# Attention scores from two float32r parts in half-height array tiles, in place of three bfloat16 parts

### What is the reference?

```python
def _L0_attn_ref(x, q_w, k_w, v_w, o_w):            # x is the layer-normed input
    q, k, v = (proj(q_w), proj(k_w), proj(v_w))     # 16 heads of 16
    scores = jnp.einsum('bhid,bhjd->bhij', q, k) / math.sqrt(HEAD_DIM)
    distance = jnp.abs(pos[None, :] - pos[:, None]).astype(jnp.float32)
    scores = scores + -distance * slopes[:, None, None]
    scores = jnp.where(pos[None, :] <= pos[:, None], scores, -jnp.inf)
    attn = jax.nn.softmax(scores, axis=-1)
    out = jnp.einsum('bhij,bhjd->bhid', attn, v)
    return out.transpose(0, 2, 1, 3).reshape(b, l, D_MODEL) @ o_w

x = x + _L0_attn_ref(_layernorm(x), ...)
x = x + _L0_ffn_ref(_layernorm(x), ...)   # each token through one of 8 experts, 256 -> 1024 -> 256
```

### Which lines change?

q and k are now cut into two float32 parts: a bit mask keeps the high bits of the value, and the rest is the second part. A head's contraction has three products of parts (48 rows), 2 rows for the bias and 2 for the maximum: 50 or 52 rows in place of 99 or 102. The parts are read by TensorE as float32r. Even heads lie on partitions 0 to 51, odd heads on partitions 64 to 115, and the two heads of a pair are issued one behind the other. In diagonal steps the mask products of a pair come after both score products. PSUM of a projection is free once ScalarE has copied it. The buffers have the same size as before, but lie at the front of the arena, so that the expert weights come in another order.

```diff
-KS, KE = 99, 102
-QPART = (0, 0, 0, 1, 1, 2)
-KPART = (0, 1, 2, 0, 1, 0)
+KS, KE = 50, 52
+HALF_ROWS = 64
+HIGH_BITS = -4096
+QPART = (0, 0, 1)
+KPART = (0, 1, 0)
...
-        qk_dram = nc.dram_tensor("qk_parts", [2, 3, B * D, L], BF16).ap()
+        qk_dram = nc.dram_tensor("qk_parts", [2, 2, B * D, L], F32).ap()
...
             def load_group(n, u):
-                for r, (a, c) in enumerate(zip(QPART, KPART)):
-                    rows = slice(16 * r, 16 * r + 16)
-                    q_src = qk_dram[0, a, bass.ds(n * 64, 64), :]
-                    sp.dma_start(q_aug[u][rows], q_src.rearrange("(h d) (f t) -> d f h t", h=HG, f=2)
-                                 ).then_inc(aug_in[u], 16)
...
+                for odd in range(2):
+                    base = HALF_ROWS * odd
+                    for r, (a, c) in enumerate(zip(QPART, KPART)):
+                        rows = slice(base + 16 * r, base + 16 * r + 16)
+                        q_src = qk_dram[0, a, n * 64:n * 64 + 64, :].rearrange("(h o d) t -> o d h t", h=2, o=2)
+                        sp.dma_start(q_rows[u][rows], q_src[odd].rearrange("d h (f t) -> d f h t", f=2)
+                                     ).then_inc(aug_in[u], 16)
...
             # GpSimd, per projection
-                    pool.tensor_tensor(parts[:, f, i, 2 * HALF:], resid[:, i % 2], parts[:, f, i, HALF:2 * HALF],
+                    pool.tensor_tensor(parts[:, f, i, HALF:], parts[:, f, i, HALF:], parts[:, f, i, 0:HALF],
                                        ALU.subtract).then_inc(part3_s, 1)
...
             # VectorE, per projection
-                    dve.scalar_tensor_tensor(out=resid[:, i % 2], in0=ps[:, 2 + i, :],
-                                             scalar=HD ** -0.5 if i < 2 else 1.0, in1=p1,
-                                             op0=ALU.mult, op1=ALU.subtract).then_inc(resid_s, 1)
-                    dve.wait_ge(resid_s, k)
-                    dve.tensor_copy(parts[:, f, i, HALF:2 * HALF], resid[:, i % 2]).then_inc(part2_s, 1)
+                    dve.tensor_scalar(parts[:, f, i, 0:HALF].bitcast(I32), parts[:, f, i, HALF:].bitcast(I32), HIGH_BITS,
+                                      None, ALU.bitwise_and).then_inc(part2_s, 1)
...
             # TensorE, score chunk
+                rows = slice(HALF_ROWS * (h % 2), HALF_ROWS * (h % 2) + KS)
                 pe.matmul(ps[:, score_bank(n, s, h), 0:chunk_cols(s)],
-                          q_aug[u][0:KS, t // 4, h, (t % 4) * P:(t % 4 + 1) * P],
-                          k_aug[u][0:KS, h, c * HALF:c * HALF + chunk_cols(s)],
+                          q_aug[u][rows, t // 4, h // 2, (t % 4) * P:(t % 4 + 1) * P],
+                          k_aug[u][rows, h // 2, c * HALF:c * HALF + chunk_cols(s)],
                           start=True, stop=True).then_inc(s_ready, 1)
...
             # TensorE, chunk of the projections
-                    after(pe, resid_s, 8 * b + 4 * f + i - 3)
+                    after(pe, part1_s, 8 * b + 4 * f + i - 3)
...
             # TensorE, exp scores
                 for h in (2 * p, 2 * p + 1):
-                    mm = pe.matmul(ps[:, h, c:], k_aug[u][0:KE, h, kt * P:(kt + 1) * P],
-                                   q_aug[u][0:KE, half, h, c:], start=True, stop=s not in DIAG)
-                    if s in DIAG:
-
+                    rows = slice(HALF_ROWS * (h % 2), HALF_ROWS * (h % 2) + KE)
+                    mm = pe.matmul(ps[:, h, c:], k_aug[u][rows, h // 2, kt * P:(kt + 1) * P],
+                                   q_aug[u][rows, half, h // 2, c:], start=True, stop=s not in DIAG)
+                if s in DIAG:
+                    for h in (2 * p, 2 * p + 1):
                         mm = pe.matmul(ps[:, h, c:c + P], identB[:, :], laterB[:, :], start=False, stop=True)
                 mm.then_inc(st_ready, 1)
```

More of the change, by code:

```diff
@@ L52 @@
 F32, BF16, I32 = mybir.dt.float32, mybir.dt.bfloat16, mybir.dt.int32
+F32R = mybir.dt.float32r
 AX = mybir.AxisListType.X
@@ L191, in layer_kernel @@
     with ctx:
-        qk_dram = nc.dram_tensor("qk_parts", [2, 3, B * D, L], BF16).ap()
+        qk_dram = nc.dram_tensor("qk_parts", [2, 2, B * D, L], F32).ap()
+        alibi_dram = nc.dram_tensor("alibi_rows", [G, 2, 2, 2, L], F32).ap()
+        ones_dram = nc.dram_tensor("one_rows", [2, 2 * L], F32).ap()
         pk_dram = nc.dram_tensor("packed_tokens", [TOK, PK], F32).ap()
@@ L215, in layer_kernel @@
         mx = sb("mx", [P, 4, HG, TC], F32)
-        nm = sb("nm", [P, 2, HG * TC], F32)
-        mparts = sb("mparts", [P, 3, HG * TC], BF16)
-        mrows = sb("mrows", [3 * HG * TC, 2, P], BF16)
+        nm = sb("nm", [P, 3, 2, HG // 2 * TC], F32)
+        mparts = sb("mparts", [P, 2, 2, HG // 2 * TC], F32)
+        mrows = sb("mrows", [2 * HG * TC, 2, P], F32)
         cumB = sb("cumB", [P, 2, E], BF16)
@@ L241, in layer_kernel @@
         ARENA = 44040
+        AUG = HG * L
+        with nc.sbuf_tensor("aug", [P, UNROLL * AUG], F32R) as aug:
+            pass
         arena = sb("arena", [P, ARENA], F32)
@@ L258, in carve @@
             return v, at + cols
-        va, p0 = carve(0, [NG * KT * 64])
-        q_aug, k_aug, v_grp, probs = [], [], [], []
+        va, p0 = carve(UNROLL * AUG, [NG * KT * 64])
+        q_aug, k_aug, q_rows, k_rows, v_grp, probs = [], [], [], [], [], []
         for u in range(UNROLL):
[L264 to L267, removed]
+            q = aug[:, u * AUG:u * AUG + 2 * L]
+            k = aug[:, u * AUG + 2 * L:(u + 1) * AUG]
+            for to, rows in ((q_aug, q), (q_rows, q.bitcast(F32))):
+                to.append(rows.rearrange("p (f h t) -> p f h t", f=2, h=2))
+            for to, rows in ((k_aug, k), (k_rows, k.bitcast(F32))):
+                to.append(rows.rearrange("p (h t) -> p h t", h=2))
         x_in, a0 = carve(p0, [2, TC, D])
@@ L283, in layer_kernel @@
         ao, c0 = carve(p1, [2, KT, D])
-        parts, a0 = carve(p1, [2, 4, 3 * HALF], BF16)
-        resid, a0 = carve(a0, [2, HALF])
+        parts, a0 = carve(p1, [2, 4, 2 * HALF])
         xr, c0 = carve(c0, [2, TC, D])
@@ L306, in layer_kernel @@
         weights_in = sem("weights_in")
-        CONSTS = 14
+        CONSTS = 20
         const_in = sem("const_in")
@@ L322, in layer_kernel @@
         part1_s = sem("part1_s")
-        resid_s = sem("resid_s")
+        rows_in = sem("rows_in")
         part2_s = sem("part2_s")
@@ L389, in layer_kernel @@
         pk_rows = pk_dram.rearrange("(j t p) c -> j p t c", t=TC, p=P)
-        AUG_DMAS = 2 * len(QPART) + 1
+        AUG_DMAS = 4 * len(QPART) + 2
         def after(eng, s, value):
@@ L461, in _ @@
             load_x(0, 0)
+            sp.dma_start(alibi_dram, alibi).then_inc(rows_in, 16)
+            sp.dma_start(ones_dram, ones).then_inc(rows_in, 16)
             sp.dma_start(identF[:, :], ident).then_inc(weights_in, 16)
@@ L477, in _ @@
             sp.dma_start(b2r[:, :], b2row.broadcast_to([P, E * D])).then_inc(const_in, 16)
+            sp.wait_ge(rows_in, 32)
             for u in range(UNROLL):
-                sp.dma_start(q_aug[u][96:KS], ones.rearrange("r (f h t) -> r f h t", f=2, h=HG)).then_inc(const_in, 16)
-                sp.dma_start(k_aug[u][KS:KE], ones.rearrange("r (h t) -> r h t", h=HG)).then_inc(const_in, 16)
+                for base in (0, HALF_ROWS):
+                    sp.dma_start(q_rows[u][base + 48:base + 50].rearrange("r f h t -> r (f h t)"), ones_dram
+                                 ).then_inc(const_in, 16)
+                    sp.dma_start(k_rows[u][base + 50:base + 52].rearrange("r h t -> r (h t)"), ones_dram
+                                 ).then_inc(const_in, 16)
             sp.wait_ge(fill, 1)
@@ L485, in load_group @@
             def load_group(n, u):
-                for r, (a, c) in enumerate(zip(QPART, KPART)):
-                    rows = slice(16 * r, 16 * r + 16)
-                    q_src = qk_dram[0, a, bass.ds(n * 64, 64), :]
-                    sp.dma_start(q_aug[u][rows], q_src.rearrange("(h d) (f t) -> d f h t", h=HG, f=2)
-                                 ).then_inc(aug_in[u], 16)
[L492 to L495, removed]
+                for odd in range(2):
[5 more added lines that the diff above has]
+                                     ).then_inc(aug_in[u], 16)
+                        k_src = qk_dram[1, c, n * 64:n * 64 + 64, :].rearrange("(h o d) t -> o d h t", h=2, o=2)
+                        sp.dma_start(k_rows[u][rows], k_src[odd]).then_inc(aug_in[u], 16)
+                    sp.dma_start(k_rows[u][base + 48:base + 50], alibi_dram[n % G, odd]).then_inc(aug_in[u], 16)
             def chunk(b, f, last):
@@ L505, in chunk @@
                     sp.dma_start(dst.rearrange("a p t -> p a t"),
-                                 parts[:, f, i].rearrange("p (a t) -> p a t", a=3)).then_inc(parts_out[f], 16)
+                                 parts[:, f, i].rearrange("p (a t) -> p a t", a=2)).then_inc(parts_out[f], 16)
                 if isinstance(b, int) and (b, f) == (0, 1):
```

(73 more changed lines are left out.)

### What did one profiled run look like?

One profiled execution on the slowest core, in us unless ns is written; L12 is line 12 of the kernel. 1 busy time (PEld: TensorE's weight loads), 2 busy tenths in 40 slices (PEclk: granted clock), 3 DMA queues, 4 the chain that ended last, 5 costly groups with the idle time before them and its releaser, 6 DMA issues.

```text
span 1135.0 us, 19352 instructions
## 1 busy us (share of the span) xinstructions
PE 983.7 (87%) x5816; PEld 543.2 (48%) x5817; DVE 683.3 (60%) x2115; ACT 457.9 (40%) x813; POOL 328.4 (29%) x552
## 2 busy tenths in 40 slices
PE   6979899999899897898898998650599999999995
PEld 3556233343434443444344433440367666676764
DVE  4477888888787776677777772142144444444442
ACT  2333256666556455455564565310122222222221
POOL 4345100000063252342621624351122222222221
PEclk9989699999999999999999998965799999999998
DMA  6864544444238509518457259881111111111100
GB/s 214 146 226 145 80 58 58 58 59 60 35 41 96 77 19 85 69 37 79 59 74 71 28 140 213 246 181 20 29 49 44 47 38 52 40 47 39 42 21 2
DMA packets 80555, 88.63 MB, mean 78 GB/s; under 512 B 22443, under 2 KB 64798, under 8 KB 80290
## 3 DMA queue, kind: packets, MB, share of 16 engines
q1 hardware_dynamic: 63972, 58.33, 34.9%
q10 hardware_dynamic: 10496, 16.78, 4.9%
q0 software_dynamic: 6016, 12.63, 3.9%
HBM read 63.80 MB, written 26.25 MB: 79 GB/s over the span
## 4 chain that ended last, share of the span: by engine, by line
PE 74%; DVE 11%; DMA 6%; issue 3%; SPq 1%; POOL 1%; ACTq 1%; ACT 1%; another core or an unknown queue 0%; POOLq 0%; DVEq 0%
PE ps L1277 12%; PE ps L1347 12%; PE ps L1523 12%; PE ps L1541 12%; PE ps L1330 9%; PE ps L1225 6%; DVE ps L976 4%; PE ps L1289 4%; DMA expert_lists<-tok_id,slot 3%; DVE mx L979 3%; PE ps L1386 2%; PE ps L1306 2%; PE ps L1334 2%; ACTq L835 1%; PE ps L1407 1%
## 5 line engine op out<-in xcount | busy, mean ns | idle before, releaser
L881 ACT ACTIVATE arena<-ps 128x1024 f32<-128x1024 f32 (+3 forms) x384 | 301.0, 811 | 187.6 <-PE ps L1334 133.0
L976 DVE CUSTOM_DVE_ANT_0 ps<-ps,maskF 128x512 f32<-128x512 f32 (+3 forms) x512 | 243.4, 511 | 83.4 <-PE ps L1277 79.3
L1277 PE MATMUL ps<-arena 99*128 99x512 bf16 (+3 forms) x768 | 233.2, 337 | 51.3 <-DVE arena L996 28.8
L1330 PE MATMUL ps<-arena 102*128 102x512 bf16 (+3 forms) x768 | 206.0, 331 | 5.7 <-DMA arena<-mrows 2.6
L979 DVE TENSOR_REDUCE mx<-ps 128x1 f32<-128x512 f32 x256 | 165.9, 683 | 49.8 <-PE ps L1277 45.0
L1277 PEld LDWEIGHTS ps<-arena 99*128 99x128 bf16 x768 | 71.6, 97 | 240.6 <-DVE mx L976 72.5
L1347 PE MATMUL ps<-arena 128*32 128x512 f32 (+3 forms) x1536 | 164.7, 501 | 0.0
L1225 PE MATMUL ps<-identF,arena 128*128 128x128 f32 x710 | 105.7, 280 | 60.7 <-DMA arena<-packed_tokens,ids_g 39.2
L1541 PE MATMUL ps<-arena 128*128 x624 | 147.3, 379 | 1.0 <-ACT arena L929 1.0
L1523 PE MATMUL ps<-arena 128*128 x312 | 142.0, 598 | 1.5 <-DVE arena L1182 1.5
L1541 PEld LDWEIGHTS ps<-arena 128*128 128x128 f32 x624 | 115.6, 190 | 31.6 <-issue 19.4
(11 more groups left out here) (114 smaller groups left out, 901.5 us busy)
## 6 DMA issues: line engine op xcount, KB each, us to landing
arena<-qk_parts SPq DMA_DIRECT2D x192, 128.0 KB
arena<-in_L_ffn_w_dram ACTq DMA_DIRECT2D x16, 1024.0 KB, 12.2
qk_parts<-arena SPq DMA_DIRECT2D x32, 384.0 KB, 2.6
packed_tokens<-arena SPq DMA_DIRECT2D x8, 1026.0 KB, 21.0
arena<-in_L_attn_x_dram SPq DMA_DIRECT2D x16, 512.0 KB, 5.4
arena<-mrows SPq DMA_DIRECT2D x96, 4.0 KB, 1.7
b2r<-in_L_ffn_b_dram SPq DMA_DIRECT2D x1, 1024.0 KB
ids_g<-expert_lists SPq DMA_DIRECT2D x39, 0.5 KB, 2.0
```

The costliest lines, as they stand in the source:

```text
L881: act.activation(probs[s % 3][:, 2 * p:2 * p + 2, c:], ps[:, 2 * p:2 * p + 2, c:], ACT.Exp).then_inc(exp_s, 1)
L976: dve.tensor_tensor_reduce(src, src, maskF[:, HALF - w:], 1.0, LOW, ALU.add, ALU.max, dst).then_inc(max_s, 1)
L1277: pe.matmul(ps[:, score_bank(n, s, h), 0:chunk_cols(s)], q_aug[u][0:KS, t // 4, h, (t % 4) * P:(t % 4 + 1) * P], k_aug[u][0:KS, h, c * HAL ...
L1330: mm = pe.matmul(ps[:, h, c:], k_aug[u][0:KE, h, kt * P:(kt + 1) * P], q_aug[u][0:KE, half, h, c:], start=True, stop=s not in DIAG)
```

### What were the times without the change?

| | |
|---|---|
| time, median of 3 runs (lowest to highest) | 1137.24 us (1135.8 to 1137.44) |
| time of the profiled execution | 1136.77 us |
| its span | 1135.0 us |
| TensorE matmul (PE) busy | 983.7 us, 87% |
| TensorE weight load (PEld) busy | 543.2 us, 48% |
| VectorE (DVE) busy | 683.3 us, 60% |
| ScalarE (ACT) busy | 457.9 us, 40% |
| GpSimd (POOL) busy | 328.4 us, 29% |
| mean granted TensorE clock | 0.947 of full speed |

### What was expected?

TensorE was taken to bound the groups, then VectorE after the change. Fifteen groups saving about 4 us each, the last about 2, and projections 0 to 3 gave 1137 - 62, about 1075 us, range 1050 to 1142 us.

### Did it help?

The edit cost 24.4% of the run time.

The changed kernel takes 1418.82 us (median of 4 runs, 1405.99 to 1438.02) against 1136.76 us for the kernel before (4 runs, 1135.8 to 1137.44). The ratio is 1.2444, with a 95% interval of 1.2399 to 1.249: 24% slower, where 5% faster was forecast. The ratio leaves out executions more than 1.5% above the fastest of their kernel, which for the changed kernel is one of the four, 1438.02 us, and that is the profiled one (span 1436.2 us, mean clock 0.739, the other three 0.747 to 0.758).

A forecast was written before the change was run, and what follows sets the result against it.

The forecast's parts named there:

- Two score matmuls in a row: each further one costs 0.22 us: Attention groups: each further 512-column score matmul costs 0.22 us; eight sets of 4608 columns make 15.8 us of a group.
- its strongest way to lose: Score matmuls: pairs do not overlap, 128-column scores pay 0.11 us loads, first maxima wait longer; about 1150 us; slower: chance 0.20.
- a group was to need 29 us of TensorE and take 33: Attention groups: TensorE time falls 5 us to about 29; with VectorE's hand-overs a group takes about 33, saving about 4.
- Neighbouring heads run side by side: Score matmuls: even and odd heads on opposite row halves overlap, as the value product's four narrow heads already do.
- The float32r load is about 0.11 us and a pair's two loads fit under its pass: Score pairs: float32 weight loads are the limit, about 0.11 us each, for a pair as long as its one shared pass.
- VectorE becomes the bound at 30.4 us a group: Attention groups: TensorE at about 29 us falls under VectorE's 30.4 us, so VectorE sets the pace.
- The projections gain 0 to 3 us, because TensorE is the bound there: Projections: VectorE loses a 0.69 us operation and a cast per part, but TensorE is the bound; gain 0 to 3 us.

### Why was the prediction wrong?

The main cause of the 24% is TensorE's granted clock, worth about 230 of the 290 us by which the attention groups grew (an estimate, worked out below). The new score matmuls use 50 or 52 of the array's 128 rows, the old ones 99 or 102, and with them the granted clock falls to 1.2 GHz for 635 of the 875 us of the attention groups (before: 21 of 585 us), though TensorE is busy 93% of that stage. That it is the rows was shown in two ways. The kernel before, with its bfloat16 score matmuls cut to 35 and 38 rows, still one behind the other at the same spacing for their clock, and without the mask products between them, went from 1137 to 1480 us, its mean clock from 0.947 to 0.669. And with float32r score matmuls over 114 and 116 rows the kernel took 1188 us at a mean clock of 0.948, over 68 and 70 rows 1384 us at 0.788, with the same spacing at 2.4 GHz.

Point by point:

- *Two score matmuls in a row: each further one costs 0.22 us.* This is the step that failed. The number was read at a clock of 1.00 and used as a property of the matmul, for matmuls of half the height. In the changed kernel the clock is 1.2 GHz for 73% of the groups' time, and two heads of 512 columns side by side then take 0.43 us at best, 0.59 us behind a full-height matmul and 0.73 us between two. The prediction did not mention the clock; neither did its strongest way to lose, which came to 1150 us. Where a group was to need 29 us of TensorE and take 33, groups 1 to 14 took 50.6 to 65.6 us.
- *Neighbouring heads run side by side.* Right where two are neighbours: most start 3 to 4 ns apart and end together. But half of the score chunks have no neighbour of their kind, because one stands on either side of each value product, and 106 of the 384 pairs of exp scores start more than 0.15 us apart. With the two heads of a pair put on the same half of the rows, the kernel took 1474 us, 55 us more; other neighbours still ran side by side there, so that the whole worth of it was not measured.
- *The float32r load is about 0.11 us and a pair's two loads fit under its pass.* Wrong in size. At 2.4 GHz a pair of 512 columns takes 0.33 to 0.34 us when a half-height matmul stands before it or behind it, and 0.43 us between two full-height ones, hardly less than the 0.44 us of two in a row before. Its load records take 0.18 us. Read as bfloat16 in the same half-height tiles, a pair takes 0.24 us and 0.33 us between full-height ones, and the kernel takes 1240 us; so float32r costs the pair about 0.1 us behind a full-height matmul, and the change back to full height about 0.1 us in either type. That the 0.1 us of float32r is the load, not hidden, fits the length of its records but was not tested apart. Over 116 rows one float32r matmul of 512 columns follows another after 0.24 us; the 0.11 us of the prediction came from such full-height loads. A group of the kind that takes 33.1 us before would take about 37 us at 2.4 GHz in the changed kernel (an estimate: group 2 took 51.4 us, 41.1 of them at half clock, and group 1, all at half clock, 56.4 us; 10.3 / (1 - 41.1 / 56.4) = 38, and the same with group 3 gives 36). That is 4 us more, 60 us over the groups, and not 4 us less: without any loss of clock the kernel would have come to about 1200 us by this estimate, slower as well. The rest of the 290 us, about 230, is the clock.
- *VectorE becomes the bound at 30.4 us a group.* It never came to that: it is busy half the time of the groups.
- *The projections gain 0 to 3 us, because TensorE is the bound there.* The reason held (the projection matmuls are busy 60.3 us, before 60.1, with 0.6 us of idle time ahead of them in both), and the removed work of VectorE was worth nothing. The groups start 5.9 us later, with 7 us more at 1.2 GHz ahead of them; whether that is why was not tested.

The Trainium skill ("TensorE: Matmul & The Clock Gate", Terms) describes a monitor that "watches PE busy-ness and gates its clock". By busy time as the profile counts it, these runs disagree: 97% busy at 1.2 GHz with 38 rows, 91% busy (525.9 of 579 us) at 2.4 GHz with 102. The measurement decides: with score matmuls of few rows a busy TensorE did not keep 2.4 GHz here.

What stays open: how the clock depends on the rows between 70 and 99; whether it goes by rows issued or by rows with data (over 116 rows k was zero in 64 of them, but q had data on 52 of these, and over 70 rows neither had any on 18); what part the 512 missing mask products, which are full-height work, had in the run of 1480 us; and how much of the changed kernel's lost clock comes from waiting for loads in addition to its few rows. The bfloat16 tiles, which wait less, had 346 us at half clock and not 635, so that such waiting has a part, or matmuls side by side count together; no run separates these.

### What carries over to other kernels?

Read the granted clock beside every duration of a matmul before using it in a sum, and ask whether the change leaves as many rows of the array at work: a bfloat16 matmul of 512 columns took 0.22 us at 2.4 GHz over 102 rows and over 38, so that fewer rows save no TensorE time by themselves, and here they cost half the clock for most of the stage. Packing two short matmuls into the two halves of the array did not pay in any run here. What stood against it, apart from the clock, were float32r loads and the 0.1 us at each change between half-height and full-height matmuls; before counting on pairs, count in the issue order how many matmuls have a neighbour on the other half. A test that costs little is to cut the rows alone in the old kernel and look at the clock.

### What did the runs show of the hardware that was not expected?

- The clock falls with TensorE 97% busy when the score matmuls are 35 or 38 rows high, and stays there: 871 of the 922 us of the groups at 1.2 GHz.
- It falls with the height even above half the array: mean 0.71 in the groups with 68 and 70 rows, 0.98 with 114 and 116, at the same spacing at 2.4 GHz.
- A change between half-height and full-height matmuls costs some 0.1 us each way at 2.4 GHz: a bfloat16 pair of 512 columns takes 0.32 us to a full-height matmul and 0.24 us to another pair, and a mask 0.15 us to a half-height matmul and 0.06 us to a full-height one. A float32r pair with full-height matmuls on both sides takes 0.43 us.
- A half-height matmul runs side by side with whatever stands next to it on the other half, of the other kind too: with the heads of a pair on the same half, 265 of the 286 that still started together were a score chunk and an exp score.
- Added full-height matmuls can bring the clock back: groups with 48 more of them took 49.5 us at 2.4 GHz, where the same groups without them took 50.6 to 56.4 us, at 1.2 GHz for 40 us or more of it. Over the whole kernel it did not pay (1497 us against 1419).
